# FFN activations: high and low halves in row layout, moved by transposing DMAs, and the down product one tile behind

**Profile.** The page is one execution under the profiler, slowest core; times in us unless marked ns, Lnnn a source line. Parts: engine busy times, 40 slices in busy tenths (PEclk is TensorE's granted clock), DMA queues, the critical chain, the costliest instruction groups (busy, mean ns, idle before and its releaser), DMA issues. The chain is left out here.

```text
span 1191.3 us, 22408 instructions
## 1 busy us (share of the span) xinstructions
PE 1105.5 (93%) x7786; PEld 638.6 (54%) x7786; DVE 1030.8 (87%) x1771; ACT 414.6 (35%) x651; POOL 428.9 (36%) x500
## 2 busy tenths in 40 slices
PE   5899999999999988789998998999899999989997
PEld 4777777777777644344444444444444444444453
DVE  6888888888888769999999999999999999999973
ACT  5455555555555532121222212122221212222121
POOL 5466666666666522321222132122213212221211
PEclk8999999999999999999999999999999999999999
DMA  6111111111111001211221221122122112212210
GB/s 207 37 37 53 35 53 35 53 37 53 35 53 35 9 1 26 50 42 50 62 55 42 60 65 42 48 64 55 42 58 67 42 48 63 57 42 57 61 51 27
DMA packets 41713, 59.90 MB, mean 50 GB/s; under 512 B 10044, under 2 KB 28093, under 8 KB 41687
## 3 DMA queue, kind: packets, MB, share of 16 engines
q1 hardware_dynamic: 41253, 59.53, 17.6%
q10 hardware_dynamic: 434, 0.01, 0.0%
HBM read 21.62 MB, written 8.39 MB: 25 GB/s over the span
## 5 line engine op out<-in xcount | busy, mean ns | idle before, releaser
L1056 POOL TENSOR_TENSOR h_q<-h_neg,h_nscale 128x768 f32<-128x768 f32 x64 | 101.9, 1592 | 388.3 <-DVE h_neg L1213 388.3
L1372 PE MATMUL down_ps<-Fh,hTh 128*128 128x512 f16 x352 | 134.2, 381 | 49.5 <-DVE hTl L1247 46.2
L1338 PE MATMUL up_ps<-Fh,zTh 128*128 128x512 f16 (+1 forms) x384 | 139.4, 363 | 7.2 <-DVE h L1190 7.2
L1097 ACT ACTIVATE h_abs<-h_x 128x768 f32<-128x768 f32 x64 | 47.3, 783 | 274.5 <-DVE h_x L1201 274.5
L1338 PE MATMUL gate_ps<-Fh,zTh 128*128 128x512 f16 (+1 forms) x384 | 138.8, 361 | 2.6 <-PEq L139 1.1
L1338 PE MATMUL up_ps<-Fh,zTl 128*128 128x512 f16 (+1 forms) x384 | 139.4, 363 | 0.0
L1338 PE MATMUL up_ps<-Fl,zTh 128*128 128x512 f16 (+1 forms) x384 | 139.4, 363 | 0.0
L1338 PE MATMUL gate_ps<-Fh,zTl 128*128 128x512 f16 (+1 forms) x384 | 138.8, 361 | 0.0
L1338 PE MATMUL gate_ps<-Fl,zTh 128*128 128x512 f16 (+1 forms) x384 | 138.8, 361 | 0.0
L1372 PE MATMUL down_ps<-Fh,hTl 128*128 128x512 f16 x352 | 134.2, 381 | 0.0
L1372 PE MATMUL down_ps<-Fl,hTh 128*128 128x512 f16 x352 | 134.0, 381 | 0.0
(11 more groups left out here) (186 smaller groups left out, 2795.9 us busy)
## 6 DMA issues: line engine op xcount, KB each, us to landing
landed<-turned SPq DMA_DIRECT2D x464, 60.0 KB, 2.0
w_raw<-in_units SPq DMA_DIRECT2D x33, 256.0 KB, 2.8
X<-in_x SPq DMA_DIRECT2D x32, 256.0 KB, 2.7
out_x<-X SPq DMA_DIRECT2D x32, 256.0 KB, 2.1
X<-in_Wk SPq DMA_DIRECT2D x2, 512.0 KB, 6.9
X<-in_Wq SPq DMA_DIRECT2D x2, 512.0 KB, 9.1
X<-in_Wv SPq DMA_DIRECT2D x1, 1024.0 KB, 9.6
X<-in_Wo SPq DMA_DIRECT2D x1, 1024.0 KB, 10.7
```

Source lines behind the costliest of these rows:

```text
L1056: nc.gpsimd.tensor_tensor(blocks(h_q[:, halves[i]]), blocks(h_neg[:, halves[i]]), block_scalars(h_nscale[:, half_blocks[i]], half_blocks[i ...
L1097: nc.scalar.activation(h_abs[:, halves[i]], h_x[:, halves[i]], ACT.Abs, scale=STEP).then_inc(S["h_abs"], 1)
L1338: last = nc.tensor.matmul(dst[:, 0:width(c)].rearrange("p (u n) -> p u n", n=P), x[:, a, at], w[:, units + first:units + first + count, k, :],
L1372: last = nc.tensor.matmul(down_ps[:], x[:, a, at], K[y][:, w], start=(i == 0 and n == 0), stop=(i == NT - 1 and n == 2))
```

**Old kernel.**

| what | value |
|---|---|
| time, median of three runs | 1192.48 us (1192.36 to 1192.52) |
| span of the profiled execution | 1191.3 us |
| TensorE matmul busy | 1105.5 us, 93% |
| VectorE busy | 1030.8 us, 87% |
| GpSimd busy | 428.9 us, 36% |
| ScalarE busy | 414.6 us, 35% |
| granted TensorE clock | 9 tenths or more in all slices but the first, 8 |

**Reference program.**

```python
def fp4_quant_dequant(x):
    xb = x.reshape(shape[:-1] + (shape[-1] // BLOCK, BLOCK))
    scale = jnp.max(jnp.abs(xb), axis=-1, keepdims=True) / 6.0
    scale = jnp.maximum(scale, jnp.float32(1e-12))
    xn = xb / scale
    idx = jnp.searchsorted(_MID, jnp.abs(xn))
    q = _GRID[idx] * jnp.sign(xn) * scale
    return q.reshape(shape)

def fp4_linear(x, w):
    return jnp.einsum('bsk,nk->bsn', fp4_quant_dequant(x), fp4_quant_dequant(w))

gate = fp4_linear(x, w_gate)          # x is 4096 rows of 512, w_gate and w_up are 1408 x 512
y = fp4_linear(x, w_up)
h = jax.nn.silu(gate) * y
return fp4_linear(h, w_down)          # w_down is 512 x 1408

x = x + jnp.tanh(g_xattn[0]) * attention(layernorm(x), ctx_1024, mask, Wq, Wk, Wv, Wo)
x = x + jnp.tanh(g_ffn[0]) * ffn(layernorm(x), w_gate, w_up, w_down)
```

**Patch.** The square transposes of VectorE, the arrays `turned` and `landed` and the 16 plain DMAs per tile go away. ScalarE rounds z and h to float16 where they lie, in row layout (`z_h`, `h_h`), and VectorE subtracts there too (`z_l`, `h_l`, h in two pieces of 768 and 640 columns). Four transposing DMAs per tile, all issued by SyncE one after the other, write `zTh`, `zTl`, `hTh` and `hTl`. Down of tile t - 1, not of tile t - 2, stands behind gate and up of tile t on TensorE, and the residual of tile t - 1 behind the quantisation of tile t on VectorE; the low halves of h of tile t - 1 are made behind the first chunk of tile t. The first z tile goes by DMA too, and only the last tile's h is still transposed by TensorE. SyncE's loop is written out for all tiles. The core of the diff (names of semaphores and the waits of GpSimd's two quantising steps, which now wait for `z_lo` and `h_lo`, are left out):

```diff
-        turned, landed = (sb(n, [P, 4, (NT + KC) * SQ]) for n in ("turned", "landed"))
+        z_h, z_l = (sb(n, [P, D], F16) for n in ("z_h", "z_l"))
+        h_h, h_l = (sb(n, [P, INNER], F16) for n in ("h_h", "h_l"))
 
...
-            def land(tiles):
-                at = slice(tiles.start * SQ, tiles.stop * SQ)
-                for tokens in range(4):
-                    for columns in range(4):
-                        sp.dma_start(landed[columns * SQ:(columns + 1) * SQ, tokens, at],
-                                     turned[tokens * SQ:(tokens + 1) * SQ, columns, at]).then_inc(landing, 16)
+            def by_chunk(ap):
+                return ap.rearrange("p (c n) -> p c n", n=P)
+
+            def turn_z(t, a):
+                sp.wait_ge(S["z_hi"], t)
+                sp.dma_start_transpose(by_chunk(zTh[:, a, :]), z_h[:]).then_inc(zT_in[a], 16)
+                sp.wait_ge(S["z_lo"], t)
+                sp.dma_start_transpose(by_chunk(zTl[:, a, :]), z_l[:]).then_inc(zT_in[a], 16)
+
+            def turn_h(t, a):
+                wait_past(sp, S["down"], t - 1)
+                sp.wait_ge(S["h_hi"], 2 * t + 2)
+                sp.dma_start_transpose(by_chunk(hTh[:, a, :]), h_h[:]).then_inc(hT_in[a], 16)
+                sp.wait_ge(S["h_lo"], 2 * t + 2)
+                sp.dma_start_transpose(by_chunk(hTl[:, a, :]), h_l[:]).then_inc(hT_in[a], 16)
 
             def store(t):
+                sp.wait_ge(S["out"], t + 1)
                 sp.dma_start(A["out"][bass.ds(t * P, P), :], tile(t)).then_inc(stored, 16)
 
-            h_part, z_part, both = slice(0, NT), slice(NT, NT + KC), slice(0, NT + KC)
-            sp.wait_ge(S["z_turned"], 1)
-            land(z_part)
-            for t in (1, 2):
-                sp.wait_ge(S["h_turned"], 2 * t)
-                land(both)
-
-
-            with sp.Fori(3, LATE) as t:
-                sp.wait_ge(S["h_turned"], 2 * t)
-                land(both)
-                store(t - 3)
-            sp.wait_ge(S["h_turned"], 2 * LATE)
-            land(h_part)
-            for t in range(LATE - 3, TILES):
-                sp.wait_ge(S["out"], t + 1)
-                store(t)
+            turn_z(1, 1)
+
+            def step(t, a, j):
+                if past(t, 1):
+                    turn_h(t - 1, 1 - a)
+                if ahead(t, 2):
+                    sp.wait_ge(S["up"], NC * t + NC)
+                    turn_z(t + 2, a)
+                if past(t, 2):
+                    store(t - 2)
+
+            for t in range(TILES):
+                step(t, t % 2, t // 2)
+            store(LAST - 1)
+            store(LAST)
             sp.wait_ge(stored, 16 * TILES)
 
...
-            def z_high(t, a):
-                if is_tile(t, 1):
-                    act.wait_ge(S["zT_ps"], 1)
-                    nc.scalar.activation(zTh[:, a, :], z_ps[:], ACT.Copy).then_inc(S["zT_hi"], 1)
-                else:
-                    act.wait_ge(landing, TURN * (t - 1))
-                    nc.scalar.activation(by_tile(zTh[:, a, :]), landed_by_tile[:, NT:], ACT.Copy).then_inc(S["zT_hi"], 1)
+            def z_high(t, a, j):
+                act.wait_ge(S["z_q"], t)
+                if not is_tile(t, 1):
+                    act.wait_ge(zT_in[1 - a], LANDED * j)
+                nc.scalar.activation(z_h[:], z_q[:], ACT.Copy).then_inc(S["z_hi"], 1)
 
...
-            def h_high(t, a):
-
-                act.wait_ge(landing, TURN * (t + 2))
-                nc.scalar.activation(by_tile(hTh[:, a, :]), landed_by_tile[:, 0:NT], ACT.Copy).then_inc(S["hT_hi"], 1)
-
-            def late_high(t, c):
-                act.wait_ge(S["late_ps"], NC * (t - LATE) + c + 1)
-                act.wait_ge(S["down"], t - 1)
-                nc.scalar.activation(hTh[:, t % 2, cols(c)], late_ps[c][:, 0:width(c)], ACT.Copy).then_inc(S["late_hi"], 1)
+            def h_high(t, i, landed):
+                act.wait_ge(S["h_q"], 2 * t + i + 1)
+                if landed is not None:
+                    act.wait_ge(*landed)
+                nc.scalar.activation(h_h[:, halves[i]], h_q[:, halves[i]], ACT.Copy).then_inc(S["h_hi"], 1)
+
+            def late_high(c):
+                act.wait_ge(S["late_ps"], c + 1)
+                act.wait_ge(S["down"], LAST - 1)
+                nc.scalar.activation(hTh[:, LAST % 2, cols(c)], late_ps[c][:, 0:width(c)], ACT.Copy).then_inc(S["late_hi"], 1)
 
...
             def step(t, a, j):
                 gate(t, a, 0)
+                if is_tile(t, 0):
+                    z_high(1, 1, 0)
                 if ahead(t, 2):
                     z_magnitude(t + 2)
-                if ahead(t, 1) and not is_tile(t, 0):
-                    z_high(t + 1, 1 - a)
-                if past(t, 2):
-                    h_high(t - 2, a)
+                if past(t, 1):
+                    landed = (hT_in[a], LANDED * j) if past(t, 2) else None
+                    h_high(t - 1, 0, landed)
+                    h_high(t - 1, 1, None)
                 gate(t, a, 1)
-                if is_tile(t, 0):
-                    z_high(1, 1)
-                if is_tile(t, TILES - 1):
-                    for c in range(NC):
-                        late_high(LATE, c)
+                if ahead(t, 2):
+                    z_high(t + 2, a, j + 1)
                 gate(t, a, 2)
                 h_magnitude(t, 0)
                 h_magnitude(t, 1)
 
             over_tiles(act, step)
             for c in range(NC):
-                late_high(TILES - 1, c)
+                late_high(c)
...
-            def z_turn(t):
-                dve.wait_ge(S["z_q"], t)
-                wait_past(dve, landing, TURN * (t - 2))
-                nc.vector.transpose(turned_by_tile[:, NT:], by_tile(z_q[:])).then_inc(S["z_turned"], 1)
-
-            def z_low(t, a):
-                dve.wait_ge(S["zT_hi"], t)
-                if is_tile(t, 1):
-                    nc.vector.tensor_tensor(zTl[:, a, :], z_ps[:], zTh[:, a, :], ALU.subtract).then_inc(S["zT_lo"], 1)
-                else:
-                    nc.vector.tensor_tensor(by_tile(zTl[:, a, :]), landed_by_tile[:, NT:], by_tile(zTh[:, a, :]),
-                                            ALU.subtract).then_inc(S["zT_lo"], 1)
+            def z_low(t, a, j):
+                dve.wait_ge(S["z_hi"], t)
+                if not is_tile(t, 1):
+                    dve.wait_ge(zT_in[1 - a], LANDED * j)
+                nc.vector.tensor_tensor(z_l[:], z_q[:], z_h[:], ALU.subtract).then_inc(S["z_lo"], 1)
 
...
-            def h_turn(t, i):
-                dve.wait_ge(S["h_q"], 2 * t + i + 1)
-                dve.wait_ge(landing, TURN * (t + 1))
-                nc.vector.transpose(turned_by_tile[:, half_tiles[i]], by_tile(h_q[:, halves[i]])).then_inc(S["h_turned"], 1)
-
-            def h_low(t, a):
-                dve.wait_ge(S["hT_hi"], t + 1)
-                nc.vector.tensor_tensor(by_tile(hTl[:, a, :]), landed_by_tile[:, 0:NT], by_tile(hTh[:, a, :]),
-                                        ALU.subtract).then_inc(S["hT_lo"], 1)
-
-            def late_low(t, c):
-                dve.wait_ge(S["late_hi"], NC * (t - LATE) + c + 1)
-                nc.vector.tensor_tensor(hTl[:, t % 2, cols(c)], late_ps[c][:, 0:width(c)], hTh[:, t % 2, cols(c)],
+            def h_low(t, i, landed):
+                dve.wait_ge(S["h_hi"], 2 * t + i + 1)
+                if landed is not None:
+                    dve.wait_ge(*landed)
+                nc.vector.tensor_tensor(h_l[:, halves[i]], h_q[:, halves[i]], h_h[:, halves[i]], ALU.subtract).then_inc(S["h_lo"], 1)
+
+            def late_low(c):
+                dve.wait_ge(S["late_hi"], c + 1)
+                nc.vector.tensor_tensor(hTl[:, LAST % 2, cols(c)], late_ps[c][:, 0:width(c)], hTh[:, LAST % 2, cols(c)],
                                         ALU.subtract).then_inc(S["late_lo"], 1)
 
...
                 if more:
                     ln_stats(t + 2, a)
                     dve.wait_ge(S["stats"], t + 2)
-                if past(t, 2):
-                    scale_out(t - 2, a)
+                if past(t, 1):
+                    scale_out(t - 1, 1 - a)
                 if more:
                     ln_moments(a)
                     ln_apply(t + 2, a)
                     z_block_max(t + 2)
                     z_block_scale(t + 2)
                     z_block_inverse(t + 2)
+                if is_tile(t, 0):
+                    z_low(1, 1, 0)
+                if more:
                     z_divide(t + 2)
                 hidden(t, a, 0)
                 h_block_max(t, 0)
+                if past(t, 1):
+                    landed = (hT_in[a], LANDED * j) if past(t, 2) else None
+                    h_low(t - 1, 0, landed)
+                    h_low(t - 1, 1, None)
                 if more:
                     z_round(t + 2)
-                if ahead(t, 1) and not is_tile(t, 0):
-                    z_low(t + 1, 1 - a)
-                if past(t, 2):
-                    h_low(t - 2, a)
                 hidden(t, a, 1)
```

(83 more changed lines are left out.)

**Effect.** The edit saved 3.7% of the run time.

| | before | after |
|---|---|---|
| time, median | 1192.5 us (1192.36 to 1192.59, 4 runs) | 1148.5 us (1146.5 to 1149.3, 4 runs) |
| span of the profiled execution | 1191.3 us | 1147.2 us |
| VectorE busy | 1030.8 us | 949.1 us |
| TensorE matmul busy | 1105.5 us, 93% | 1101.3 us, 96% |

The ratio is 0.9625, with a 95% interval of 0.9611 to 0.9639: 44 us faster. In the profile before, the slices in which VectorE is busy for nine tenths are the sixteenth to the thirty-eighth (the fifteenth shows 6, the thirty-ninth 7); in the profile after, most slices of the FFN show eight tenths for VectorE and nine for TensorE.

The account below looks back on a forecast made before the run. VectorE was taken as the full engine at 23.3 us a tile; relieved, TensorE would bound at about 21.65 us. The sum was 1192.5 - 46 + 3 = 1149 us, range 1139 to 1205.

Parts of the forecast that it names:

- TensorE waits for VectorE's low half, and that wait can be won: FFN, before the first down product: TensorE idles 46.2 us in 28 waits, released by VectorE's hTl; almost all is won.
- A tile then takes TensorE's 21.65 us: FFN tile: with VectorE lighter, TensorE becomes the limit at 23.3 - 1.65 = 21.65 us a tile.
- VectorE falls to 20.3 us, clear of TensorE: FFN tile: without the square transposes and with a cheaper low half, VectorE needs about 20.3 us, below TensorE.
- The chain to the low halves is 17.2 us, and the transposes may land 4.4 us after it: VectorE from third h chunk through both low halves: 17.2 us; transposes landing within 4.4 us after that cause no wait.
- The estimate of 3 to 5 us for the landing: Two transposing DMAs of h, 360 KB each, the high one issued a microsecond earlier, land in 3 to 5 us.
- Only half of a late landing shows, as a late down also delays the next: Down one tile behind: a landing later than the budget costs half of its excess per tile.
- About 3 us are lost to partial waits: Whole kernel: partial waits take about 3 us back from the 46 us won.
- all of 46 us could be won: TensorE's idle time before down in the FFN: almost all of 46 us is won, less about 3 us.
- The way to slower, a transposing DMA of 7 us, one after the other: h's transposing DMAs take 7 us each in sequence; down waits 4.3 us a tile, kernel 1269 us; slower overall 0.23.
- The low half falls to 1.8 us because the work is contiguous in row layout: VectorE's low half of h: 2.45 us falls to 1.8 us in two row-layout pieces, at about z's contiguous rate.

**Why the prediction was right, and where its sizes were off.**

**The main cause.** VectorE set the period of an FFN tile before, 23.21 us, while TensorE needs 21.38 us for gate, up and down. The change takes two square transposes off VectorE (1.66 and 0.70 us a tile) and makes the low half of h cheaper (2.45 to 1.70 us). The period fell to 21.68 us. Over 27 tiles that are steady in both kernels the gain is 40.9 us; what comes before them, the first tile of the FFN above all, gives 1.7 us back, and what comes behind them gains 5.0 us. That makes the 44 us, from 1192.5 to 1148.5 us. Two runs show that it is VectorE's load, and not the way in which the halves are moved: with 1.40 us of square transposes taken out of the kernel before, and nothing else changed, it took 1155.6 us; with 2.36 us of them put back into the changed kernel, their results unused, it took 1196.5 us.

**TensorE waits for VectorE's low half, and that wait can be won: right.** TensorE waited 46.2 us in 28 tiles for the low half of h; after the change 5.9 us of waiting before down are left in the same stage, for the DMA of the low half. In the whole execution the wait before down went from 49.5 to 9.3 us and the wait of the up product for VectorE from 7.2 to 4.2 us, 43.2 us together. A new wait of 3.1 us stands before the transposes of the last tile, and TensorE is busy for 4.2 us less; with both it is 44.3 us, beside the 44.1 us between the two spans.

**A tile then takes TensorE's 21.65 us: the right neighbourhood, by two errors that met.** The prediction took one distance, 23.3 us, for the mean of 23.21 us (the tiles alternate between 23.1 and 23.3 us), and so placed TensorE's own time at 21.65 us. It is 21.38 us: with down standing two tiles behind in the changed kernel, the down products start 21.38 us apart in every tile and TensorE never idles from 600 to 1086 us. The mean distance would have given 21.56 us; the other 0.18 us are missing because the recorded wait of 1.65 us is less than the 23.21 - 21.38 = 1.83 us that a tile lost. The other 0.30 us of the measured 21.68 us are what the landing costs. That 21.65 us met 21.68 us was luck.

**VectorE falls to 20.3 us, clear of TensorE: wrong by 1 us, without harm.** Free of TensorE, its round is 21.27 us (down two tiles behind) or 21.1 us (square transposes put back, less their 2.36 us). The busy time did fall by 3 us: from 600 to 1086 us VectorE was busy for 454.3 of 486 us before and for 428.1 us in the run with down two tiles behind, which as shares of the rounds of 23.21 and 21.27 us is 21.7 and 18.7 us. But what is left of a round, its idle time, grew from 1.5 to 2.5 us, as `z_l` now stands right behind a chain of GpSimd (`z_q`) and ScalarE (`z_h`) and waits 0.62 us a tile for it (17.3 us in 28 tiles); where the rest of that 1.0 us comes from was not followed. VectorE and TensorE now need the same time within 0.1 to 0.3 us. An estimate from these numbers: a step that takes more off VectorE alone could win at most the 0.30 us a tile between 21.68 and 21.38 us, and only by letting the low halves land earlier.

**The chain to the low halves is 17.2 us, and the transposes may land 4.4 us after it: right, within 0.2 us.** From the third chunk at 798.22 us to the end of the low halves at 815.41 us it was 17.2 us. The low half's DMA was issued at 815.79 us and lands in 3.8 us, 4.2 us after the end of the chain. With TensorE's true 21.38 us the budget is 4.2 us as well, which is why down waited in 13 of about 28 tiles, by 0.45 us on average. The estimate of 3 to 5 us for the landing held.

**Only half of a late landing shows, as a late down also delays the next: right in size, at the one lateness tried.** One more transposing DMA ahead of the low half delayed it by 1.7 us; the period grew by 0.88 us and the kernel to 1175.7 us. The down products start 23.43 and 21.74 us apart in turn. If every second tile were free of the lateness, as the argument has it, the shorter distance would be 21.38 us; it is 0.36 us more, and down waited in every tile.

**About 3 us are lost to partial waits: too small.** With down two tiles behind, as before, the wait for the landing is gone and the kernel takes 1142.0 us, 6.5 us less. So the halves in row layout with transposing DMAs are worth 50.5 us, and moving down one tile closer gives 6.5 us of that back. Those 6.5 us are a difference: with down one tile behind, the 30 distances between the down products come to 11.3 us more than 30 times 21.38 us, 3.1 us of it behind the first, which ran at half the clock after a wait (10.21 us instead of 7.28 us), while down two tiles behind loses some of that at other places, as in its waits for VectorE before up (8.7 us instead of 4.2 us). That all of 46 us could be won was too low by 4.5 us and the 3 us of partial waits too low by 3.5 us. The two errors cancel, so that the sum came out at 1149 us by luck, beside a mechanism that was right.

**The way to slower, a transposing DMA of 7 us, one after the other: it did not come.** The DMAs of h land in 3.6 and 3.8 us, and their issues follow one another after 1.4 us, so that they overlap. The forecast gave a slower kernel a chance of 0.23 and named this as the strongest way to it, at 1269 us, but its range ended at 1205 us and so left that case out. The Trainium skill, in "Advanced Engine Details and Errata", section "X-Bar Transpose (TRN2)", says that transposing DMAs on TRN2 are as fast as regular ones. This trace bears that out in part only: 128 KB of z landed in 2.4 us where 256 KB of plain store took 2.3 us, and the measurement decides.

**The low half falls to 1.8 us because the work is contiguous in row layout: the size was right (1.70 us), the reason was not.** In the kernel before, GpSimd has no `z_q` left to write beside the last two low halves of h that VectorE takes from `landed`. These took 1.63 and 1.62 us, with the same instruction and in the old layout; the 28 others took 2.48 us, and each ran beside `z_q` for 1.0 us of it (start, duration, instruction, idle before):

```profile
811.31 1.44 POOL L1047 TENSOR_TENSOR z_q<-z_neg,z_nscale 128x512 f32<-128x512 f32 x1 [5.36 <-DVE z_neg L1170]
811.75 2.48 DVE L1247 TENSOR_TENSOR hTl<-landed,hTh 128x1408 f16<-128x1408 f32 x1
...
1133.96 1.63 DVE L1247 TENSOR_TENSOR hTl<-landed,hTh 128x1408 f16<-128x1408 f32 x1 [0.57 <-ACT hTh L1102]
```

So the low half got cheaper because it now comes ahead of `z_q`, and the trace shows no part of the row layout in it. `z_q` gains too, 1.06 us where it took 1.44 us. The Trainium skill, in "GPSIMD Engine Reference", section "1. Specifications", has GpSimd's SBUF interface shared with VectorE, with contention for instructions of VectorE that have two SBUF inputs, as this subtraction has. The trace agrees, by these 0.85 us and by a pair that the change left alone. In the changed kernel `h_neg` of 768 columns took 0.96 us with GpSimd idle, and `h_neg` of 640 columns 2.00 us with GpSimd at `h_q`:

```profile
803.42 0.96 DVE L1200 SCALAR_TENSOR_TENSOR h_neg<-h_abs,h_x 128x768 f32<-128x768 f32 x1
804.29 0.82 DVE L1194 SCALAR_TENSOR_TENSOR h_x<-h_abs,h_x 128x640 f32<-128x640 f32 x1
804.54 1.93 POOL L1052 TENSOR_TENSOR h_q<-h_neg,h_nscale 128x768 f32<-128x768 f32 x1 [7.80 <-DVE h_neg L1200]
805.15 2.00 DVE L1200 SCALAR_TENSOR_TENSOR h_neg<-h_abs,h_x 128x640 f32<-128x640 f32 x1
```

Not every overlap costs VectorE time: `h_x` between them, with the same inputs, was already running when `h_q` began, and took 0.82 us. It follows, as an estimate that no run tested, that the kernel before could have had these 0.85 us a tile by its order alone.

**What to carry to other kernels.**

Read the load of a pipelined stage as a round per engine, work and inner waits together: the engine with the longest round sets the period, and what it sheds is worth only the distance to the second, here 1.8 us of the 3.1 us shed. When work moves to another engine or a DMA, its result comes back later, so give its consumer one more tile of distance, or count the landing into the chain; here about half of 1.7 us of added lateness showed. Before a cheaper instruction is put down to its new layout, look for an execution of the old one that had the other engines idle beside it. A work that is put back with its result unused is a cheap test of which engine sets the period.

**What the runs showed of the hardware that was not expected.**

A transposing DMA keeps SyncE for 1.2 to 1.7 us while it issues (in the median 1.19 and 1.27 us for the two of z, 1.39 and 1.66 us for the two of h), a plain store of 256 KB for 0.58 us:

```profile
814.37 1.37 SPq L1010 DMA_TRANSPOSE hTh<-h_h  x1
815.79 1.69 SPq L1012 DMA_TRANSPOSE hTl<-h_l  x1
820.05 1.19 SPq L1003 DMA_TRANSPOSE zTh<-z_h  x1
...
822.60 0.58 SPq L1016 DMA_DIRECT2D out_x<-X  x1
```

z has 4 blocks of 128 columns and h has 11, so that the issue grows far less than the size: one DMA for both halves might be the cheaper form, which was not tried. The packets of the execution rose from 41,713 to 140,914, those under 512 bytes from 10,044 to 125,116, and the DMA engines' share from 600 to 1086 us from 21% to 27%. What that costs was not tested apart.

In the FFN of the changed kernel TensorE's granted clock fell once, where the first tile leaves TensorE idle. By stretches of 4 us (clock is the column behind POOL):

```profile
460.00:464.00 4.00, 0.66 (x3) 0.33 (x4) 3.78 (x8) 1.29 (x3) 0.05 (x1) 0.78 0.00 0
464.00:468.00 4.00, 3.35 (x11) 1.27 (x9) 3.82 (x6) 1.18 (x3) 0.79 (x1) 0.50 0.58 107
...
472.00:476.00 4.00, 4.00 (x11) 1.44 (x10) 3.96 (x8) 1.53 (x2) 0.31 (x1) 0.51 0.04 7
476.00:480.00 4.00, 4.00 (x20) 1.77 (x19) 2.35 (x2) 0.00 (x0) 2.98 (x2) 1.00 0.00 0
```

TensorE had waited 4.2 us for VectorE's first h chunks and then 2.6 us for the first landing, and ran at 0.50 (1.2 GHz) until about 476 us; the first down product took 10.21 us instead of 7.28 us.
